# Cross attention by 64-feature heads in place of folded weights

**Profile.** How to read it: one execution, slowest core, us unless ns; L and a number is a source line. 1 busy time by engine, 2 the same in 40 slices (tenths; PEclk the granted TensorE clock), 3 DMA queues, 4 the chain that set the end, 5 groups by cost and what they waited for, 6 DMA issues and landing times.

```text
span 276.1 us, 5143 instructions
## 1 busy us (share of the span) xinstructions
PE 247.8 (90%) x1694; PEld 215.4 (78%) x1694; DVE 187.8 (68%) x541; ACT 167.5 (61%) x512; POOL 101.2 (37%) x162
## 2 busy tenths in 40 slices
PE   0789699999998788999999999999989877997995
PEld 0368579999986677999999989989978566976884
DVE  4779899915103797685766749896698577696563
ACT  2275365765636877899988778788776412632220
POOL 3675338245104354465643333755231053000000
PEclk9999979999999999999999999999999999999999
DMA  6991020000040000000000000000000000000101
GB/s 182 291 303 60 0 85 2 1 0 4 0 171 2 0 1 4 0 0 2 4 0 0 4 1 2 0 2 1 0 1 2 0 2 0 0 4 0 38 0 40
DMA packets 4763, 8.36 MB, mean 30 GB/s; under 512 B 625, under 2 KB 3074, under 8 KB 4738
## 3 DMA queue, kind: packets, MB, share of 16 engines
q1 hardware_dynamic: 4738, 8.04, 9.8%
HBM read 7.52 MB, written 0.52 MB: 29 GB/s over the span
## 4 chain that ended last, share of the span: by engine, by line
PE 64%; DVE 23%; issue 3%; DMA 3%; POOL 3%; ACT 2%; SPq 1%; DVEq 0%; ACTq 0%
PE bank L514 11%; PE bank L515 10%; PE bank L516 10%; PE bank L722 8%; PE bank L639 8%; PE bank L733 5%; PE bank L824 4%; DMA shared_raw<-in_wkT 3%; DVE nmx L1315 2%; DVE stats L1141 2%; PE bank L717 2%; DVE turned L1327 2%; DVE cn L1156 1%; DVE tiles_raw L1422 1%; DVE shared_raw L1428 1%
## 5 line engine op out<-in xcount | busy, mean ns | idle before, releaser
L437 POOL TENSOR_TENSOR shared_raw<-shared_raw,rr 128x512 f32<-128x512 f32 x32 | 33.3, 1040 | 50.8 <-DVE rr L1323 50.8
L1094 ACT ACTIVATE shared_raw<-bank,nm 128x128 f32<-128x128 f32 x128 | 45.1, 372 | 4.6 <-DVE nm L1316 4.6
L1315 DVE TENSOR_REDUCE nmx<-bank 128x4 f32<-128x512 f32 x32 | 22.1, 690 | 22.2 <-PE bank L722 21.7
L722 PEld LDWEIGHTS bank<-cnT,tiles_raw 128*128 128x128 f32 x256 | 33.7, 192 | 1.1
L722 PE MATMUL bank<-cnT,tiles_raw 128*128 128x128 f32 x256 | 33.7, 275 | 0.0
L1053 ACT ACTIVATE tiles_raw<-bank,cols 128x512 f32<-128x512 f32 x18 | 12.4, 686 | 31.7 <-PE bank L516 31.6
L905 ACT ACTIVATE turned<-bank 128x512 fp32r<-128x512 f32 x40 | 24.0, 607 | 10.1 <-PE bank L620 4.5
L905 ACT ACTIVATE tiles<-bank 128x512 fp32r<-128x512 f32 x32 | 19.2, 599 | 16.0 <-PE bank L516 15.8
L1094 ACT ACTIVATION_READ_ACCUMULATOR shared_raw<-bank,nm 128x1 f32 x128 | 27.2, 212 | 0.0
L514 PE MATMUL bank<-turned,ups 128*128 128x512 f32 x60 | 26.8, 447 | 0.1
L356 POOL TENSOR_TENSOR rstd<-ve,mhalf 128x4 f32<-128x4 f32 x12 | 12.3, 1021 | 35.3 <-DVE ve L1146 35.3
(11 more groups left out here) (223 smaller groups left out, 658.5 us busy)
## 6 DMA issues: line engine op xcount, KB each, us to landing
ups_raw<-in_we SPq DMA_DIRECT2D x2, 576.0 KB, 4.3
ups_raw<-in_w SPq DMA_DIRECT2D x1, 768.0 KB, 7.6
w<-in_w SPq DMA_DIRECT2D x1, 768.0 KB, 8.9
late_raw<-in_we SPq DMA_DIRECT2D x1, 576.0 KB, 3.6
xr<-in_x SPq DMA_DIRECT2D x2, 256.0 KB, 3.8
ctxT<-in_ctxT SPq DMA_DIRECT2D x1, 512.0 KB, 4.7
late_raw<-in_wqT SPq DMA_DIRECT2D x1, 512.0 KB, 6.4
shared_raw<-in_wkT SPq DMA_DIRECT2D x2, 256.0 KB, 7.7
```

The lines of the kernel that those rows point to most:

```text
L437: pool.tensor_tensor(pr[s % 3][:, :, :], pr[s % 3][:, :, :], bc(rr[:, s % 2, :], P), op=ALU.mult).then_inc(pn_ready, 1)
L722: mm = pe.matmul(bank[s % 2][:, i * P:(i + 1) * P], tT[2 * (s // 2 % 2) + i // 2][:, b * P:(b + 1) * P], cnT[:, (g * GB + b) * P:(g * GB + ...
L1094: act.activation(pr[k % 3][:, i, :], bank[k % 2][:, i * P:(i + 1) * P], ACT.Exp, bias=nm[:, k % 2, i:i + 1], accum_out=rs[:, k % 2, i:i + ...
L1315: link(dve.tensor_reduce(nmx[:, s % 2, :], b4(s % 2), axis=AX.X, op=ALU.max, negate=True))
```

**Old kernel.**

| what | us |
|---|---|
| median of the runs | 280.06 |
| the profiled execution, its time / its span | 277.99 / 276.1 |
| PE / VectorE / ScalarE / GpSimd busy in the span | 247.8 / 187.8 / 167.5 / 101.2 |
| PE busy in 11 to 30 (folds, window attention) | 16.28 of 19 |
| PE busy in 30 to 44 (first MLP product at 40.20) | 11.41 of 14 |
| PE busy in 44 to 70 and 70 to 85 (MLP) | 26.00 of 26, 15.00 of 15 |
| PE busy in 85 to 226 (attention) | 131.66 of 141 |
| PE busy in 226 to 276 (MoE) | 43.23 of 50 |

**Task.**

```python
xn = _ln(x, ln1_s, ln1_b);  cn = _ln(context, lnc_s, lnc_b)
q = xn @ Wq;  k, v = jnp.split(cn @ Wkv, 2, axis=-1)          # 128 -> 16 heads x 64
q, k, v = to_heads(q), to_heads(k), to_heads(v)
k = concat(null_kv[0], k);  v = concat(null_kv[1], v)
sim = where(mask, einsum('bhid,bhjd->bhij', q * scale, k), -big)
out = einsum('bhij,bhjd->bhid', softmax(sim), v)
x = x + tanh(g) * _ln(out.reshape(b, n, 1024) @ Wo, lno_s, lno_b)
# before it: window attention and a 2-expert MLP; behind it: a 16-expert MoE
```

**Change tried.** Weights are no longer folded. They are turned by TensorE, and queries (fp32r, per pair of heads), keys and values (fp32) are computed; those of the first group beside the MLP, those of the second group inside the attention loop. A step has 8 score tiles (2 heads, 4 batches), so there are 16. Head r of a pair lies on partitions 64r to 64r+63: scores contract over 64 rows, values write 64 partitions. Probabilities, values and projection are plain fp32; the projection writes tokens by features, so the output is not turned back. The loads are reordered, window attention runs ahead of the weight work, and the second context group is normalised during the MLP.

```diff
-STEPS = NG * PAIRS * GB // 2
+STEPS = NG * PAIRS
+UNITS = {**{k: [("k", k - 1)] for k in range(1, 6)}, **{k: [("v", k - 6)] for k in range(6, 10)},
+         **{k: [("k", k - 5), ("v", k - 6)] for k in range(10, 13)}, 13: [("v", 7)]}
 # sync: loads
-            sp.dma_start(wqT, wqT_in).then_inc(ld["wqk"], 16)
-            sp.wait_ge(blk_clear, 1)
-...
+            sp.dma_start(ctx[:, :, :], ctx_in).then_inc(ld["ctx"], 16)
+            sp.dma_start(wkT, wkT_in).then_inc(ld["wk"], 16)
+            sp.dma_start(rows[:, :], rows_in.partition_broadcast(P)).then_inc(ld["rows"], 16)
+            sp.dma_start(w1raw, w1_in).then_inc(ld["w1"], 16)
+            sp.dma_start(wvT, wvT_in).then_inc(ld["wv"], 16)
+            sp.dma_start(wqT, wqT_in).then_inc(ld["wq"], 16)
 # tensor: folds out; turned weights, keys and values in
-                    mm = pe.matmul(bank[6 + n % 2][:, 2 * i * P:2 * (i + 1) * P], left[:, c, :],
-                                   right[:, c, :, :], start=True, stop=True)
+                    mm = pe.transpose(bank[k][:, i * P:(i + 1) * P], src[:, 4 * half + i, :], ident[:, :])
+            def keys(k, g, n):
+                return pe.matmul(bank[k][:, :], wkc[:, n, :], cnT[:, g * N:(g + 1) * N], start=True, stop=True)
+            def values(k, g, n):
+                half, b = divmod(n, GB)
+                return pe.matmul(bank[k][:, :], cnT[:, (g * GB + b) * P:(g * GB + b + 1) * P],
+                                 wvc[:, 4 * half:4 * half + 4, :], start=True, stop=True)
 # tensor: scores(s), attend(s) in place of gather_context(s), project(s)
+                for r in range(2):
+                    half = slice(64 * r, 64 * r + 64)
+                    pe.matmul(bank[2 * (s % 2) + r][:, :], first[half, :], maskb[half, g * N:(g + 1) * N],
+                              start=True, stop=True)
+                for b in range(GB):
+                    batch = slice(b * P, (b + 1) * P)
+                    for r in range(2):
+                        half = slice(64 * r, 64 * r + 64)
+                        mm = pe.matmul(bank[2 * (s % 2) + r][:, batch], qT[s % 2][half, batch], kT[half, hp, batch],
+                                       start=False, stop=True, skip_group_check=True)
-                    mm = product(batch(bank[4][:, :]), [c[:, g * GB + 2 * bp + i, :] for c in cns],
-                                 [batch(t) for t in pT[s % 2]])
+                for b in range(GB):
+                    batch = slice(b * P, (b + 1) * P)
+                    for r in range(2):
+                        half = slice(64 * r, 64 * r + 64)
+                        mm = pe.matmul(bank[6][half, batch], v[:, b, hp, half], pT[s % 2][r][:, batch],
+                                       start=True, stop=True)
-                for i in range(2):
-                    mm = product(bank[6 + g][:, bp * 2 * P:(bp + 1) * 2 * P], [w[:, 2 * hp + i, :] for w in Wvo],
-                                 [t[:, i * 2 * P:(i + 1) * 2 * P] for t in uT[s % 2]],
-                                 start=(s % 16 == 0 and i == 0), stop=False)
+                for b in range(GB):
+                    batch = slice(b * P, (b + 1) * P)
+                    mm = pe.matmul(bank[7][:, batch], oT[s % 2][:, batch], wo[:, hp, :],
+                                   start=(hp == b == 0), stop=False, skip_group_check=True)
 # vector: shift(s), sums(s), probs_copy(s, r)
+                dve.tensor_reduce(nmx[:, s % 2, 0:4], b4(2 * (s % 2)), axis=AX.X, op=ALU.max, negate=True)
+                link(dve.tensor_reduce(nmx[:, s % 2, 4:8], b4(2 * (s % 2) + 1), axis=AX.X, op=ALU.max, negate=True))
+                link(dve.tensor_tensor(two(nm[:, s % 2, :]), two(nmx[:, s % 2, :]), by_head(ns0, s), op=ALU.min))
+                dve.tensor_tensor(two(d0[:, s % 2, :]), two(nm[:, s % 2, :]), by_head(ns0, s),
+                                  op=ALU.subtract).then_inc(d0_ready, 1)
                 dve.wait_ge(pz_ready, s + 1)
+                dve.wait_ge(exp_done, 8 * (s + 1))
-                dve.tensor_tensor(pT[s % 2][1], bank[3][:, :], pT[s % 2][0].bitcast(fp32),
-                                  op=ALU.subtract).then_inc(pT_sb, 1)
+                dve.tensor_copy(pT[s % 2][r], bank[4][:, :]).then_inc(pT_sb, 1)
```

More of the change, by code:

```diff
@@ L82, in gated_layers @@
         be2 = sb("be2", [EXPERTS, P])
[L83 to L92, removed]
+        mask8 = sb("mask8", [P, B * P], u8)
+        late = sb("late", [P, 2 * (EC + 1), P])
+        wqT, wkT = late[:, 0:8, :], late[:, 8:16, :]
+        we2 = late[:, EC + 1:2 * (EC + 1), :]
+        wo = sb("wo", [P, PAIRS, P])
         ident = sb("ident", [P, P])
@@ L148, in gated_layers @@
         m0 = sb("m0", [P, GB])
-        tiles, tiles_r = both("tiles", [P, 8 * N])
-        free, free_r = ([t[:, k * N:(k + 1) * N] for k in range(8)] for t in (tiles, tiles_r))
+        tiles = sb("tiles", [P, 8 * N])
+        free = [tiles[:, k * N:(k + 1) * N] for k in range(8)]
         xT, krT = free[0:2], free[2:4]
@@ L283, in misc_uses, with side_index, side_bank, side_read @@
         def misc_uses(name):
-            return MISC.index(name) + 1 - (MISC.index(name) > MISC.index("x2_1"))
+            return MISC.index(name) + 1
+        def side_index(name):
+            return [entry[0] for entry in SIDE].index(name)
+        def side_bank(name):
+            return SIDE[side_index(name)][1]
+        def side_read(name):
+            n = side_index(name)
+            who = SIDE[n][2]
+            return (side_act if who == "act" else side_dve), sum(entry[2] == who for entry in SIDE[:n + 1])
         def up_bank(u):
             return 3 + (u + 1) % 3
-        def step(s):
-            return s // 16, (s // 2) % 8, s % 2
+        def h1_bank(m):
+            return 2 * (m % 2)
+        def h3_bank(m):
+            return 2 * (m % 2) + 1
         def by_head(t, s):
-            g, hp, bp = step(s)
-            first = g * GB + 2 * bp
-            return t[:, first:first + 2, 2 * hp:2 * hp + 2].rearrange("p b h -> p h b")
+            g, hp = divmod(s, PAIRS)
+            return t[:, GRP[g], 2 * hp:2 * hp + 2].rearrange("p b h -> p h b")
         def two(ap):
@@ L381, in _, with low @@
                     True, late_consts)
-            put(pool.memset(first[:, :], 0.0), True, late_consts)
-            put(pool.memset(first[0:1, :], 1.0), False, late_consts)
-            put(pool.memset(maskb[:, :], 0.0), False, late_consts)
+            def low(pair, whole, chunks, event):
+                pool.tensor_tensor(pair[1][:, chunks, :], whole[:, chunks, :],
+                                   pair[0][:, chunks, :].bitcast(fp32), op=ALU.subtract).then_inc(*event)
+            power()
+            for n, k in enumerate((2, 0, 1)):
+                pool.wait_ge(w1_hi, n + 1)
+                low(w1s, w1raw, slice(4 * k, 4 * k + 4), (w1_lo, 1))
+                if n == 0:
+                    power()
             put(pool.memset(gsp[:, :, :], PAD), False, late_consts)
@@ L567, in fold_null_key, with side, turn_weights @@
-            def fold_null_key():
-                pe.wait_ge(gw_sb, 7)
+            def side(name):
+                earlier = [entry[0] for entry in SIDE[:side_index(name)] if entry[1] == side_bank(name)]
+                if earlier:
+                    pe.wait_ge(*side_read(earlier[-1]))
+                return side_bank(name)
+            def turn_weights(w, half):
+                k = side(f"{w}{half}")
+                pe.wait_ge(ld[w], 16)
+                src = {"wk": wkT, "wv": wvT, "wq": wqT}[w]
+                for i in range(4):
+                    mm = pe.transpose(bank[k][:, i * P:(i + 1) * P], src[:, 4 * half + i, :], ident[:, :])
+                mm.then_inc(side_full, 1)
@@ new lines, in context_gain, with context_rows @@
+            def context_gain():
+                k = side("lnc")
+                pe.wait_ge(ld["rows"], 16)
+                pe.transpose(bank[k][:, 0:P], rows[:, R_LNCS:R_LNCS + P], ident[:, :])
+                pe.transpose(bank[k][:, P:2 * P], rows[:, R_LNCB:R_LNCB + P], ident[:, :]).then_inc(side_full, 1)
+            def context_rows(g):
+                k = side(f"cn{g}")
+                pe.wait_ge(cn_raw, g + 1)
+                for b in range(GB):
+                    mm = pe.transpose(bank[k][:, b * P:(b + 1) * P], cn[:, g * GB + b, :], ident[:, :])
+                mm.then_inc(side_full, 1)
@@ new lines, in keys, with first_keys @@
+            def keys(k, g, n):
[4 more added lines that the diff above has]
+                                 wvc[:, 4 * half:4 * half + 4, :], start=True, stop=True)
+            def first_keys(n):
+                k = side(f"k{n}")
+                pe.wait_ge(*side_read("cn0"))
+                pe.wait_ge(*side_read("wk1"))
+                keys(k, 0, n).then_inc(side_full, 1)
@@ L569, in fold_null_key, with first_values, null_fold @@
+            def first_values(n):
+                k = side(f"v{n}")
+                pe.wait_ge(*side_read("wv1"))
```

(232 more changed lines are left out.)

753 lines of the change are left out of this document (313 added, 440 removed).

**After the run.** Slower: a run takes 6.6% more time than it did.

The kernel got slower: 299.97 us (median of 4 runs, 296.71 to 300.21) against 280.27 before (median of 4 runs by then), 1.0663 times as long by the means of the runs (95% interval 1.0569 to 1.0757). The profiled execution took 300.21 us, its span is 298.4.

What follows compares the result with a forecast made beforehand. With overlapped products, the loop of exponentials, sums and maxima was to bound attention: 16 steps of about 6 us, 96, some 23 less than 120; front even, MoE unchanged, drain a little lighter. Predicted 255 us, 246 to 274.

Steps and rivals of the forecast that it cites:

- TensorE's work of a step: Attention loop: a new step, doing two old ones, takes TensorE 6.85 us in series, 5.02 overlapped, against 7.30 before.
- the loop of exponentials, sums and maxima: Attention loop: with products overlapped, this is the next limit, 5.7 us a step, about 6 with hand-overs.
- all hand-overs: Attention loop: waits between engines, taking a step from 5.7 us to about 6.
- the front, counted as even: Ahead of the loop: MLP some 10 us earlier, 12 key and value units cost about 10 us.
- Neighbouring products on different halves overlap: Attention scores and values: eight fp32 products each take 0.81 us instead of 1.62; three chances in four.
- The gain of some 10 us: Front: window attention no longer waits for folded weights, so the MLP's first product may come some 10 us earlier.
- The product at 40.20: Front, kernel before: taken as the MLP's first product, which may come some 10 us earlier.
- The MoE stays: Behind the attention loop: the MoE's time was to stay unchanged.
- the drain of the loop: End of the attention loop: was to get a little lighter, no size given.
- The strongest way to a slower kernel: Loop and front: no overlap, 7.3 us steps, front grows more than it gains; 284 us; slower given 0.08.

**Why the prediction was wrong.**

The forecast was 255 us, faster than before; measured were 299.97 us, 1.0663 times the time before.

**The main cause** is the work that replaces the folds: keys and values, made on TensorE by plain fp32 products of 512 columns, here called units. The attention loop has 16 steps (2 heads and 4 batches each) and 16 units of the second group between them. With these 16 left out the kernel took 276.24 us (0.9892 of before), and from first to last scores 99.8 us instead of 123.4: they cost 23.6 us, 1.5 us each, against a whole loss of 22.3 us in the profiled spans. Without them the new loop is shorter than the old one, which needed 116.1.

**The step that failed**: the prediction added up TensorE's work of a step, with one unit, to 5.02 us, and put it under the loop of exponentials, sums and maxima of 5.7 us, with 0.3 us for all hand-overs, the waits of one engine for another. So the units were priced at nothing in the loop and a step at 6 us. Measured, a late step with one unit took 7.04 us: TensorE's work is 6.0, and the unit stands in a chain of waits through two shared PSUM banks. The 15 steps took 8.2 us on average (2.1 the first, 7.0 to 10.9 the others). A second step failed beside it: the front, counted as even, grew by 14.7 us.

In the loop, more than the units' own work is lost, which is 0.96 of the 1.5 us: they stand at a bad place in TensorE's order, and idle gaps come before stretches at half of the granted clock. With all work kept, putting the first head's transposes ahead of the unit gave 290.70 us (1.0409); filling the idle gaps with unused matmuls gave 288.77 us (1.0360) and a clock of 1.00 in the profiled execution; both together gave 283.86 us (1.0115). So the order and the clock are 16.9 us of the 22.3 (by the ratios, 5.5 of 6.6 per cent) and can be had back without dropping any work. What then remains is the later start of the loop, 92.42 us against 83.2, less 4.2 us that the loop itself saves. The 23.6 us of the units and these 16.9 us overlap and must not be summed.

Point by point:

- **Neighbouring products on different halves overlap: right, in part.** Eight score products take 0.99 us from start to start and eight value products 1.02; with the four products of one head ahead of those of the other they take 1.54 and 1.51. The prediction halved 1.62 to 0.81. The Trainium skill, "TensorEngine Tiling (Array Packing)", section "Theoretical Speedup", gives up to 2x for a small dimension of 64 or less; this trace shows 1.5x.
- **TensorE's work of a step, forecast 5.02 us: too small.** In the kernel with the better order, with almost no idle time, it measured 6.0. Scores and values took 0.4 us more than forecast, the query 0.81 instead of 0.69, the unit 0.96 instead of 0.81, the projection 0.89 instead of 0.81; the rest lies about the transposes.
- **The loop of exponentials and maxima as the limit, 5.7 to 6 us: right only without units.** There a late step took 5.87 us, and the chain that ended last ran through the exponentials, the sums and the maxima. With the units it is not the limit: a late step took 7.04 us, one with two units 9.0 to 9.4. One sum is off too: 16 steps of 6 us were set against 120 us from first to last scores, which span only 15 steps, so by its own terms the loop should have fallen to 90 us.
- **The front counted as even: wrong, by 14.7 us.** The price of the units was right: where only seven value units were left out of the MLP's unbroken work, 6.1 us went, 0.86 each, and twelve were forecast at about 10. The gain of some 10 us was not there. The product at 40.20, from which it was counted, is the MLP's third; the first moved from 37.52 to 35.49, and the fourth from 41.00 back to 45.57. TensorE runs its program in order, and the weight work was put between the parts of the window attention: a transpose that waited 3.13 us for ScalarE held up the window's values, four keys ran before the MLP's rows, and a key unit ahead of the MLP's second product waited 2.55 us for its bank. Both waits came before stretches at half clock. With the gaps filled, the fourth product came at 40.16 and the loop started 5.4 us earlier.
- **The clock was left out.** In the profiled execution before, it fell once, in 34 to 38 us, and the prediction has no term for it. After, 17.0 us of full clock were missing, and filling the gaps gave back 11.4 us of span.
- **The MoE stays: right.** From the scores of the last step to the end are 77.1 us against 76.8; the drain of the loop did not get lighter.
- **The strongest way to a slower kernel named the wrong mechanism for the loop.** It asked for no overlap and a step of 7.3 us, at 284 us. The overlap came, in part, and the step was still 7.04 us or more; its other half, a front that grows by more than it gains, did come true.

What stays open: whether keys and values as fp32r products, or another order of the front, would take the rest away was not tried. What exactly makes the clock fall is not shown either.

**What to carry to other kernels.**

When work is moved into the program of an engine that issues in order, write out one step with every wait for a shared bank. The sum of what its instructions cost (6.0 us here) is a lower bound, and the chain through two single banks added a sixth to it. Count work put "beside" a saturated TensorE at full price, 6.1 us for seven units of 0.86 us here. Look at the granted clock before calling a saving of TensorE time a gain: time freed as idle gaps can be lost again at half clock.

**What the runs showed of the hardware.**

In the changed kernel the granted clock fell to half behind idle times of TensorE of 3.13, 2.55, 1.74, 2.09 and 2.58 us, and once, near 139 us, behind two short ones of 0.69 and 0.78 us. The same pair of gaps at 121 to 123 us and at 179 to 181 us, and gaps of 0.69 and 1.19 us at 197 to 200 us, left it at full clock, so the length of the gaps alone does not tell these cases apart. Once down, it stayed there for 3 to 10 us although TensorE was then busy most of the time. One stretch as an example (windows view: busy us and instructions of PE, PEld, DVE, ACT, POOL; granted clock; DMA share; GB/s):

```profile
138.00:146.00 8.00, 7.41 (x44) 6.82 (x46) 2.23 (x6) 3.52 (x19) 2.16 (x3) 0.57 0.00 0
```

TensorE is busy for 7.41 of 8 us there, at 0.57 of the full clock: the busy time alone does not show the loss. The eight score products in this stretch take 1.8 us from start to start (144.06 to 145.85) instead of 0.99.

Plain fp32 products on two halves of 64 rows overlap only in the order in which they alternate: eight take 0.99 us so, and 1.54 us with four of one half behind four of the other.
